# Graph layer with top-2 experts: expert results added by accumulating scatters into a table of node rows, in place of a last sum

## The diff under test

The table `expert_results` and the last sum are gone. A table `sums` of node rows is filled with x by plain DMAs while the router works, and each expert result, multiplied by its gate weight, is added to its node's row by an indirect DMA that accumulates. Each of these scatters waits until the one before it has landed, since two of them may add to the same row. The gate weights go into eight more columns of `xn2_rows` and come with the gathered rows; ScalarE keeps the one that counts (`share`) and multiplies the result by it after VectorE has added the bias. At the end two plain DMAs, one from SP and one from ScalarE, copy `sums` to the output.

```diff
-    xn2_rows = nc.dram_tensor("xn2_rows", [NP, D], F32, kind="Internal").ap()
-    results = nc.dram_tensor("expert_results", [2 * NP + XT_TILES * P, D], F32, kind="Internal").ap()
+    xn2_rows = nc.dram_tensor("xn2_rows", [NP, D + NE], F32, kind="Internal").ap()
+    sums = nc.dram_tensor("sums", [NP + P, D], F32, kind="Internal").ap()
...
@@ sp_norm @@
         sp.dma_start(e_b2[:, :], a["L0_ffn_b2"].rearrange("e n -> (e n)").partition_broadcast(P), allow_slow_non_contiguous=True).then_inc(b2_loaded, 16)
+        sp.dma_start(sums[0:(NT - 1) * P, :].rearrange("(t p) d -> p t d", p=P), xres[:, 0:NT - 1, :]).then_inc(S["sums_begun"], 16)
+        sp.dma_start(sums[(NT - 1) * P:N, :], xres[0:LAST, NT - 1, :]).then_inc(S["sums_begun"], 16)
+        sp.dma_start(sums[NP:NP + P, :], xres[:, 0, :]).then_inc(S["sums_begun"], 16)
+        sp.wait_ge(S["shares_ready"], 3)
+        sp.dma_start(xn2_rows[:, D:D + NE].rearrange("(t p) e -> p t e", p=P), shares[:, :, :], allow_slow_non_contiguous=True).then_inc(S["shares_stored"], 16)
...
+    def pool_shares(pool):
+        pool.wait_ge(S["chosen_ready"], 1)
+        pool.tensor_tensor(shares[:, :, :], picks[:, 0, :, :], per_e(wts[:, 0, :]), ALU.mult).then_inc(S["shares_ready"], 1)
+        pool.tensor_tensor(rtmp[:, :, :], picks[:, 1, :, :], per_e(wts[:, 1, :]), ALU.mult).then_inc(S["shares_ready"], 1)
+        pool.wait_ge(S["shares_ready"], 2)
+        pool.tensor_tensor(shares[:, :, :], shares[:, :, :], rtmp[:, :, :], ALU.add).then_inc(S["shares_ready"], 1)
...
-    xg, hs, ye = piece(D), piece(HE), piece(D)
+    xg, hs, ye = piece(D + NE), piece(HE), piece(D)
...
@@ pool_experts @@
         def scatter(i):
             for b in range(2):
                 pool.wait_ge(S["y_ready"], i * 2 + b + 1)
-                pool.indirect_dma_start(out=results[:, :], out_offset=bass.IndirectOffsetOnAxis(ap=to_row[:, 2 * i + b:2 * i + b + 1], axis=0),
-                                        in_=ye[:, b, :], in_offset=None).then_inc(y_stored[b], 16)
+                if i * 2 + b == 0:
+                    pool.wait_ge(S["sums_begun"], 48)
+                else:
+                    pool.wait_ge(y_stored[1 - b], 16 * (i + b))
+                pool.indirect_dma_start(out=sums[:, :], out_offset=bass.IndirectOffsetOnAxis(ap=to_row[:, 2 * i + b:2 * i + b + 1], axis=0),
+                                        in_=ye[:, b, :], in_offset=None, compute_op=ALU.add).then_inc(y_stored[b], 16)
 
         for b in range(3):
             pool.wait_ge(n2_stored[b], 16 * len(range(b, NT, 3)))
+        pool.wait_ge(S["shares_stored"], 16)
         pool.wait_ge(S["rows_ready"], 3)
         gather(0)
...
             if i < STEPS - 1:
                 pool.wait_ge(S["xg_T"], i * 2 + 2)
+                pool.wait_ge(S["share_kept"], i * 2 + 2)
                 gather(i + 1)
...
@@ act_experts @@
-            if busy(i, 2):
-                for b in range(2):
+            for b in range(2):
+                if busy(i, 3):
+                    act.wait_ge(S["share_kept"], (i - 3) * 2 + b + 1)
+                    act.wait_ge(S["y_kept"], (i - 3) * 2 + b + 1)
+                    act.activation(ye[:, b, :], ye[:, b, :], ACT.Copy, scale=share[:, (i - 3) % 4, b:b + 1]).then_inc(S["y_ready"], 1)
+                if busy(i, 2):
                     e = e_of[(i - 2) * 2 + b]
...
             if busy(i, 0):
                 for b in range(2):
+                    act.wait_ge(xg_loaded[b], i * 16 + 16)
+                    act.activation(share[:, i % 4, b:b + 1], xg[:, b, ds(e_of[i * 2 + b] + D, 1)], ACT.Copy).then_inc(S["share_kept"], 1)
+                for b in range(2):
                     act.wait_ge(S["xg_T"], i * 2 + b + 1)
...
@@ dve_experts @@
-                    dve.tensor_tensor(ye[:, b, :], bank[6 + b][:, 0:D], e_b2[:, ds(e * D, D)], ALU.add).then_inc(S["y_ready"], 1)
+                    dve.tensor_tensor(ye[:, b, :], bank[6 + b][:, 0:D], e_b2[:, ds(e * D, D)], ALU.add).then_inc(S["y_kept"], 1)
...
-    def sp_combine(sp):
...
-    def dve_combine(dve):
...
-    def act_combine(act):
...
+    OUT_PIECE = N * D // P
+    assert OUT_PIECE * P == N * D
+    sums_flat, out_flat = (v.rearrange("n d -> (n d)").rearrange("(q f) -> q f", f=OUT_PIECE) for v in (sums[0:N, :], out))
+
+    def keep_out(eng, n):
         for b in range(2):
-            sp.wait_ge(y_stored[b], 16 * STEPS)
+            eng.wait_ge(y_stored[b], 16 * STEPS)
+        eng.dma_start(out_flat[n * P // 2:(n + 1) * P // 2, :], sums_flat[n * P // 2:(n + 1) * P // 2, :]).then_inc(S["out_stored"], 16)
+
+    def sp_out(sp):
+        keep_out(sp, 0)
+        sp.wait_ge(S["out_stored"], 32)
+
+    def act_out(act):
+        keep_out(act, 1)
```

More of the change, by code:

```diff
@@ L873, in pool_far @@
                 pool.sem_inc(S["pool_past"], 1)
-                pool.dma_start(xn2_rows[ds(t * P, P), :], again_x).then_inc(S["again_stored"], 16)
+                pool.dma_start(xn2_rows[ds(t * P, P), 0:D], again_x).then_inc(S["again_stored"], 16)
             pool.wait_ge(S["again_stored"], 16 * NT)
@@ L1022, in graph_layer @@
               "rows_ready",
-              "top_taken", "low_by_pool", "low_by_dve", "hots_used", "hits", "hots_ready_b", "xg_split", "he_split", "xg_split_top", "he_split_top", "xg_T", "xgT_ready", "he_ready", "hs_ready", "heT_ready", "gelu_ready", "ye_ready", "y_ready"):
+              "top_taken", "low_by_pool", "low_by_dve", "hots_used", "hits", "hots_ready_b", "xg_split", "he_split", "xg_split_top", "he_split_top", "xg_T", "xgT_ready", "he_ready", "hs_ready", "heT_ready", "gelu_ready", "ye_ready", "y_kept", "y_ready", "shares_ready", "shares_stored", "share_kept", "sums_begun", "out_stored"):
         S[n] = sem(n)
+    shares = logits
+    share = sb("share", [P, 4, 2])
     SPLIT = HC - 1
@@ L1072, in store @@
             sp.wait_ge(S["n2_ready"], t + 1)
-            sp.dma_start(xn2_rows[t * P:(t + 1) * P, :], xn2(t)).then_inc(n2_stored[t % 3], 16)
+            sp.dma_start(xn2_rows[t * P:(t + 1) * P, 0:D], xn2(t)).then_inc(n2_stored[t % 3], 16)
         sp.dma_start(e_b1[:, :], a["L0_ffn_b1"].rearrange("e (c p) -> p (e c)", p=P), allow_slow_non_contiguous=True).then_inc(b1_loaded, 16)
@@ L1107, in pool_norm @@
         ramp(jt[:, :], [[1, TT]], 0, 0)
-        ramp(tile_nr[:, :, :], [[NT, 2], [1, NT]], 1, 0)
+        ramp(tile_nr[:, :, :], [[0, 2], [1, NT]], 1, 0)
         ramp(in_tile[:, :], [[0, 1]], 0, 1)
-        ramp(no_row[:, :], [[P, TT]], 2 * NP + 1, 1)
+        ramp(no_row[:, :], [[0, TT]], NP + 1, 1)
         pool.wait_ge(S["row_done"], NT)
@@ L1172, in dve_router @@
         L(dve.scalar_tensor_tensor(out=shift[:, :], in0=ntile[:, :], scalar=float(P), in1=shift[:, :], op0=ALU.mult, op1=ALU.subtract))
+        dve.wait_ge(S["shares_ready"], 3)
         L(tt(rtmp[:, :, :], by_e(bank[0][:, 0:TN]), run_in[:, :, :].rearrange("p e t -> p t e"), ALU.add))
@@ L1210, in dve_router @@
         dve.tensor_copy(to_row[:, :], list_hit[:, :]).then_inc(S["rows_ready"], 1)
-        L(dve.tensor_scalar(list_tmp[:, :], list_row[:, :], float(NP), float(-NP), ALU.is_gt, ALU.mult))
-        L(dve.scalar_tensor_tensor(out=list_row[:, :], in0=list_row[:, :], scalar=-1.0, in1=list_tmp[:, :], op0=ALU.add, op1=ALU.add))
-        L(dve.tensor_scalar(list_row[:, :], list_row[:, :], 0.0, None, ALU.max))
+        L(dve.tensor_scalar(list_row[:, :], list_row[:, :], -1.0, 0.0, ALU.add, ALU.max))
         dve.tensor_copy(from_row[:, :], list_row[:, :]).then_inc(S["rows_ready"], 1)
@@ L1320, in step @@
                     if i > 3:
-                        pe.wait_ge(S["y_ready"], (i - 4) * 2 + b + 1)
+                        pe.wait_ge(S["y_kept"], (i - 4) * 2 + b + 1)
                     for c in range(SPLIT):
@@ L1415, in dve_experts @@
             step(i)
[L1418 to L1426, removed]
-    def sp_combine(sp):
-        def load(i, b):
-            for k in range(2):
-                sp.dma_start(y_in[:, b, k, :, :], results[ds(i * (BUFS * NC * P) + (k * NP + b * NC * P), NC * P), :].rearrange("(j p) d -> p j d", p=P)).then_inc(y_got[b], 16)
-        for b in range(2):
-            sp.wait_ge(y_stored[b], 16 * STEPS)
[L1436 to L1444, removed]
@@ L1481, in _ @@
             sp_norm(sp)
-            sp_combine(sp)
+            sp_out(sp)
         @block.gpsimd
@@ L1489, in _ @@
             pool_norm(pool)
+            pool_shares(pool)
             pool_experts(pool)
@@ L1497, in _ @@
             act_experts(act)
-            act_combine(act)
+            act_out(act)
         @block.vector
@@ L1506, in _ @@
             dve_experts(dve)
-            dve_combine(dve)
         @block.tensor
```

## The program it belongs to

```python
x = x + gnn(xn, src, dst, edge_weight, ...) + mix(xn, ...)     # xn = layernorm(x)
xf = layernorm(x)
probs = softmax(xf @ gate_w + gate_b)
top2_vals, top2_idx = top_k(probs, 2)
cw = zeros((N, 8)).at[arange(N)[:, None], top2_idx].add(top2_vals)
for e in range(8):
    h = gelu(xf @ W1[e] + b1[e])
    out += cw[:, e, None] * (h @ W2[e] + b2[e])
return x + out
```

## Where the time went without the edit

| what | value |
|---|---|
| time, median of 3 runs | 853.88 us (853.39 to 855.16) |
| profiled execution: its time, its span | 851.86 us, 850.0 us |
| busy share of the span | PE 86%, DVE 64%, POOL 59%, ACT 29% |
| chain that ended last, by engine | PE 44%, POOL 29%, issue 11%, DVE 7%, DMA 6% |
| expert steps, 680 to 720 us, busy of 40.00 us | PE 40.00, DVE 29.04, POOL 22.89, ACT 15.43; DMA 0.23 at 74 GB/s |

### Its profile

How to read it: one execution, slowest core, us unless ns; L and a number is a source line. 1 busy time by engine, 2 the same in 40 slices (tenths; PEclk the granted TensorE clock), 3 DMA queues, 4 the chain that set the end, 5 groups by cost and what they waited for, 6 DMA issues and landing times.

```text
span 850.0 us, 14772 instructions
## 1 busy us (share of the span) xinstructions
PE 730.0 (86%) x5098; PEld 677.5 (80%) x5098; DVE 544.4 (64%) x1407; ACT 250.2 (29%) x685; POOL 505.5 (59%) x533
## 2 busy tenths in 40 slices
PE   2679999889999999999999999706899999999700
PEld 2579999878999999999999999605688888888600
DVE  6746666635756767667566563399677777777454
ACT  2701111111233333333333232532333333333200
POOL 1177777777777777777777777501455555555200
PEclk9589999959999999999999999755899999999955
DMA  8574444533334334354343366420222222223185
GB/s 247 184 232 127 134 124 131 116 104 105 112 114 118 112 114 117 113 162 118 117 115 109 110 216 200 156 98 0 63 75 75 76 75 76 76 75 76 38 258 194
DMA packets 62987, 103.29 MB, mean 122 GB/s; under 512 B 15177, under 2 KB 43806, under 8 KB 62787
## 3 DMA queue, kind: packets, MB, share of 16 engines
q0 software_dynamic: 24192, 66.09, 26.7%
q1 hardware_dynamic: 35153, 32.45, 12.1%
q10 hardware_dynamic: 3570, 3.80, 1.3%
HBM read 85.21 MB, written 17.09 MB: 120 GB/s over the span
## 4 chain that ended last, share of the span: by engine, by line
PE 44%; POOL 29%; issue 11%; DVE 7%; DMA 6%; ACT 1%; ACTq 0%; DVEq 0%; SPq 0%; POOLq 0%
POOL e_w L416 28%; PE bank L1268 15%; PE bank L429 7%; PE bank L542 5%; PE bank L1325 3%; PE bank L1332 3%; PE bank L531 2%; PE bank L448 2%; PE bank L1346 1%; DMA spare<-expert_results 1%; PE bank L564 1%; DMA aggT<-xn_rows,from_row 1%; DMA e_w<-xn_rows,c_src 1%; PE bank L454 1%; PE bank L575 1%
## 5 line engine op out<-in xcount | busy, mean ns | idle before, releaser
L416 POOL DMA_INDIRECT e_w<-xn_rows,c_src x392 | 378.6, 966 | 151.9 <-issue 116.4
L429 PEld LDWEIGHTS bank<-spare,e_w 128*128 128x128 f32 x1568 | 194.2, 198 | 18.5 <-issue 14.5
L429 PE MATMUL bank<-spare,e_w 128*128 128x64 f32 x1568 | 193.4, 279 | 13.3 <-DMA e_w<-xn_rows,c_src 12.8
L1289 POOL DMA_INDIRECT aggT<-xn_rows,from_row x56 | 58.5, 1044 | 113.5 <-PE bank L1346 57.3
L614 DVE TENSOR_TENSOR aggT<-aggT,bank 128x128 f32 x98 | 27.8, 283 | 113.2 <-PE bank L429 72.7
L1268 PE MATMUL bank<-xT_parts,aggT_parts 128*128 x224 | 84.4, 388 | 2.2 <-DVE aggT_parts L1384 2.2
L1365 ACT ACTIVATE aggT<-bank,e_b 128x128 f32<-128x128 f32 x224 | 60.8, 383 | 85.2 <-PE bank L1332 85.2
L1295 POOL DMA_INDIRECT expert_results<-aggT,to_row x56 | 55.5, 990 | 34.2 <-DVE aggT L1395 26.1
L1268 PE MATMUL bank<-mix_w_parts,aggT_parts 128*128 x224 | 74.1, 341 | 0.0
L1382 DVE CAST aggT_parts<-aggT 128x256 fp32r<-128x256 f32 (+1 forms) x112 | 39.5, 353 | 37.8 <-ACT aggT L1365 31.9
L542 PE MATMUL bank<-xT,mix_w 128*128 128x128 f32 x400 | 61.7, 277 | 0.0
(11 more groups left out here) (223 smaller groups left out, 1347.0 us busy)
## 6 DMA issues: line engine op xcount, KB each, us to landing
e_w<-xn_rows,c_src POOLq DMA_INDIRECT x392, 2.8
aggT<-expert_results SPq DMA_DIRECT2D x12, 512.0 KB, 5.8
q_w<-in_L_ffn_W SPq DMA_DIRECT2D x4, 1024.0 KB, 6.2
e_w<-in_L_ffn_W SPq DMA_DIRECT2D x4, 1024.0 KB, 5.9
xn_rows<-e_w SPq DMA_DIRECT2D x5, 640.0 KB, 3.4
q_w<-xn_rows SPq DMA_DIRECT2D x25, 128.0 KB, 2.5
xn_rows<-q_w SPq DMA_DIRECT2D x25, 128.0 KB, 1.8
out<-aggT ACTq DMA_DIRECT2D x6, 512.0 KB, 4.3
```

Of the source, the lines that this page charges most:

```text
L416: pool.indirect_dma_start(out=ring[c % RING], out_offset=None, in_=xn_rows[:, :], in_offset=bass.IndirectOffsetOnAxis(ap=c_src[:, c:c + 1] ...
L429: ins = pe.matmul(win(g)[:, m * WIN:(m + 1) * WIN], ring[s][:, m * P:(m + 1) * P], onehot[:, g % HOTS, j, :], start=(j == 0 and m == 0), s ...
L1289: pool.indirect_dma_start(out=xg[:, b, :], out_offset=None, in_=xn2_rows[:, :], in_offset=bass.IndirectOffsetOnAxis(ap=from_row[:, 2 * i + ...
```

## Forecast, written ahead of the run

TensorE was taken to bound the expert steps at 7.09 us. Last landing 807.6 + 14 for steps + 4 for last pair and scaling + 12 for the copy = 838, timed median 3.9 above: 842 us, range 822 to 895.

## On the chip

New time over old: 1.0435, so slower.

The changed kernel takes 891.37 us (median; 889.78 to 895.01) against 854.52 us of the kernel before, measured beside it: 36.9 us more, a ratio of 1.0435 with a 95% interval of 1.0415 to 1.0454. It is slower; 842 us and a gain were forecast. The profiled executions have spans of 893.3 and 850.0 us.

A forecast was written before the change was run, and what follows sets the result against it.

The forecast's parts named there:

- the order of the scatters: Expert steps: each scatter waits until the one before has landed; step 7.6 us, 27 steps cost 14 us more.
- a landing above 3.7 us: Accumulating scatters in the expert steps: break-even lies at a landing near 3.7 us; 3.4 was assumed.
- its other terms: GpSimd's step apart from the landing: two gathers 2.6 us, 0.3 after the landing, issue of the second scatter 1.3.
- case on the other side: Expert steps: accumulation lands only after 5.16 us, step 10.9 us, 103 us more, about 933 us; slower 0.35.
- the side that it held less likely: Whole kernel: slower than before, given a chance of 0.35 against 0.62 for faster.
- the last sum of 42.4 us: End of kernel: the tail of loads, VectorE operations and stores goes; a 3.2 MB copy of about 12 us replaces it.
- ScalarE's scaling: Expert results: the extra ScalarE work fits in its idle time; with the last pair in sequence it adds some 4 us.
- GpSimd's step: Expert steps: two gathers, a scatter to its landing, and the second's issue; 7.6 us with the assumed landing.
- 3.4 us for the landing: Accumulating scatter in the expert steps: estimated landing, between bounds of 2.42 and 5.16 us.
- 14 us for the steps: Expert steps: the step becomes 7.6 us in place of 7.09, and 27 steps cost 14 us more.
- 4 for the last pair and the scaling: Expert scatters: the last pair in sequence and ScalarE's scaling of the results add some 4 us.

## Afterwards

### Why the prediction was wrong

**The main cause.** Two scatters may add to the same node row, so the changed kernel issues each of them only after the landing of the one before. Two go out in each expert step, and an accumulating one takes 3.8 to 4.0 us to land and 0.7 to 0.8 us more until the next starts. Two such links are the 9.34 us of the step, above the 7.1 us that TensorE needs for a step, and the 56 links took 262.4 us from the first start to the last landing, where the plain, unordered scatters took 194.7. It needs both halves: with the order kept and the addition taken out the kernel took 834.99 us, and with the addition kept and the second tile of each step sent to a table of its own, so that neighbours did not wait for each other, 826.88 us, against 891.37 us with both and 852.6 to 854.5 us before. With both kept and the step's two gathers issued between its scatters, in GpSimd's wait for the first landing, it took 901.86 us.

**What was right.** The prediction put the added cost in the order of the scatters, and named the case in which it would turn the result round: a landing above 3.7 us. That the landing came out above it, at 3.9, explains only a part of the loss: with its other terms the prediction's own reckoning gives 8.4 us a step for it, some 9 us more than the kernel before in all, where 36.9 were measured. For its case on the other side, a landing of 5.16 us, its terms add up to 931 us and not to the 933 that it gives. The measured time lies inside its range of 822 to 895 us, near the upper end, and on the side that it held less likely. It expected the last sum of 42.4 us to give way to a copy of 12 us, and the copy took 12.3 us. It expected ScalarE's scaling to fit in idle time: with two tables TensorE was busy all 40 of the 40 us from 680 to 720 us, though ScalarE's busy time there was 21.67 us, against 15.43 before. The lines are the busy times by engine (PE, PEld, DVE, ACT, POOL, then granted clock, DMA share, GB/s), first with both causes, then with plain scatters in order, then with two tables:

```profile
680.00:720.00 40.00, 34.36 (x199) 28.71 (x198) 19.96 (x48) 17.18 (x61) 23.17 (x19) 0.96 0.37 58
```

```profile
680.00:720.00 40.00, 40.00 (x260) 35.67 (x259) 28.28 (x68) 21.72 (x79) 23.43 (x24) 1.00 0.25 77
```

```profile
680.00:720.00 40.00, 40.00 (x261) 35.74 (x260) 28.59 (x69) 21.67 (x79) 29.02 (x23) 1.00 0.48 77
```

**The step that failed.** The prediction added up GpSimd's step as two gathers (2.6 us), a first scatter "to its landing and 0.3 more" with 3.4 us for the landing (3.7), and the issue of the second at the plain scatter's price (1.3): 7.6 us. Measured are a landing of 3.9 us and 0.8 until the next start, 4.7 us a link. The second scatter, with the 0.3 us behind it, holds GpSimd for 2.1 us in place of 1.3, and even that and the gathers are over just before its own link of 4.7 us is. So the step is two links, 9.34 us: 1.7 us more than the sum, over 27 steps some 47 us that it did not have. In place of 14 us for the steps and 4 for the last pair and the scaling, the scatters cost 67.7 us.

Landing and restart each fell short by about 0.5 us a link. The restart has two sizes in the trace of the kernel before. A scatter that waits for VectorE's result starts 0.27 us after it (11 of 12 such waits), and all 27 gathers that wait for TensorE's transposes start after 0.26 us, though GpSimd was idle for 2.2 us before most of them. The first gather waits for several things, the last of them VectorE's row numbers through a wait that is an instruction of its own in GpSimd's queue (POOLq L1300), and starts 0.8 us later. The chain of waits before shows both:

```profile
591.07 0.20 DVE from_row L1215
...
591.30 0.04 POOLq L1300
591.34 0.76 issue
592.10 2.33 POOL aggT L1289
...
802.28 0.43 DVE aggT L1395
802.71 0.27 issue
802.98 0.97 POOL expert_results L1295
```

A scatter of the changed kernel waits for two things, its result and the landing before it, and the wait for the landing is again an instruction of its own in the queue. Its restart was of the long size, in the run with plain scatters in order too (0.78 us for most). With two tables, where ScalarE's result comes last, the same scatters start 0.27 us after that in most steps. So it is not the idle time that makes the restart long, and not the accumulation; in these traces it goes with the wait that comes last. The long size stood in one row of the trace before. What makes a wait of its own cost the extra 0.5 us, and whether another form of the two waits would save it, wasn't tried.

With 0.77 us in place of 0.3 even the assumed 3.4 us gives, as an estimate, 2 x 4.17 = 8.3 us a step, 1.25 us above TensorE's, about 34 us over 27 steps, more than the 26 us that the shorter end and the 4 us beside it left to spare. The landing of 3.9 us with the assumed 0.3 gives 8.4 us a step and about 35 us. Either of the two alone would have turned the forecast of a gain round.

The landing of an accumulating scatter had no row. It comes 1.4 us later than a plain one's. GpSimd's instruction is 0.6 us longer (1.62 against 0.99 us); if that lies ahead of the transfer, the other 0.8 us lie behind it. No run separates the two.

The Trainium skill's page "DMA: Bandwidth & Descriptors", under "Rules for kernel authors", says that nothing holds the bytes between an accumulating DMA's read and its write, so that another accumulation of the same bytes has to wait for the earlier one's semaphore; no run here dropped that wait on a shared table. Under "Anatomy of one DMA — SWDGE (gpsimd) path" it gives about 2.0 us plus the bytes at 436 GB/s for a DMA from GpSimd, an estimate of 2.3 us for these 128 rows of 1 KB; the plain scatter's 2.42 us agrees, the accumulating one's 3.9 us does not.

**What stays open.** The router starts 4.8 us later in the profiled execution after. Some of that is spread over the graph stage (1.2 us by 96 us, 2.4 by 222 us), of whose work the change alters only the row pitch of the stored rows. In the three other kernels that carry the change the router starts at 554.61, 556.45 and 554.03 us, with the same graph stage. So 2.4 us vary from kernel to kernel with nothing changed there, and whether the other 2.4 us belong to the change stays open.

### What to carry to other kernels

Work that must go in sequence is priced as links: start, landing, and the start of the next after a wait. Compare links per step with the step of the engine that bounds the loop. Take the restart from a place in the trace where the engine waited in the same way: here it was 0.27 us after one kind of wait and 0.8 us after the other, and back-to-back issues told neither. When a sequence of accumulating scatters is too long, splitting the destination into two independent tables takes half of the links off each sequence; the price is the sum of the tables, which was left out here.

### What the runs showed of the hardware

An accumulating scatter is dearer for the DMA engines as well as for the sequence: at the same step and the same 77 GB/s the DMA share of the stretch from 680 to 720 us was 0.25 with plain and 0.48 with accumulating scatters. The queue of GpSimd's DMAs had 24,192 packets with plain and 29,568 with accumulating scatters for the same 66.32 MB, 96 packets more for each of the 56. None of this bounded a step here: with two tables and accumulating scatters TensorE was busy all 40 of those 40 us.

An indirect DMA on GpSimd started 0.26 to 0.27 us after its release in most cases where it waited itself (27 gathers after TensorE and 11 of 12 scatters after VectorE in the kernel before), and 0.73 to 0.97 us after it in 54 of 55 cases where the release came through a wait of its own in the queue (the scatters of the changed kernel).
